# Graph networks: the first aggregates of networks two and three with 127 instead of 128 weight columns

**Trace summary.** How to read it: one execution, slowest core, us unless ns; L and a number is a source line. 1 busy time by engine, 2 the same in 40 slices (tenths; PEclk the granted TensorE clock), 3 DMA queues, 4 the chain that set the end, 5 groups by cost and what they waited for, 6 DMA issues and landing times.

```text
span 713.7 us, 9963 instructions
## 1 busy us (share of the span) xinstructions
PE 703.6 (99%) x4224; PEld 533.9 (75%) x4224; DVE 305.0 (43%) x532; ACT 275.4 (39%) x453; POOL 115.9 (16%) x113
## 2 busy tenths in 40 slices
PE   7999999999999999999999999999999999999997
PEld 2468888887656888888665788888855588888886
DVE  4784214415657313232665622242275652133214
ACT  5654214414554312432545422253255452124212
POOL 0262002000346000100125400100023520010000
PEclk9999999999999999999999999999999999999999
DMA  9634000001605100000340700000043000000000
GB/s 364 221 123 159 1 1 0 1 1 28 238 16 212 69 1 1 1 1 0 118 149 16 281 1 1 0 1 1 1 138 143 3 0 1 1 1 1 1 0 31
DMA packets 10236, 41.50 MB, mean 58 GB/s; under 512 B 2256, under 2 KB 3152, under 8 KB 6096
## 3 DMA queue, kind: packets, MB, share of 16 engines
q1 hardware_dynamic: 10192, 40.87, 15.7%
HBM read 38.77 MB, written 2.10 MB: 57 GB/s over the span
## 4 chain that ended last, share of the span: by engine, by line
PE 96%; DMA 2%; DVE 1%; ACT 1%; issue 0%; SPq 0%; DVEq 0%
PE agg L1046 69%; PE agg L1005 7%; PE agg L888 4%; PE den L888 4%; PE agg L1018 4%; PE den L875 3%; PE den L862 2%; DMA raw<-adj_t 2%; PE agg L1063 1%; PE den L904 1%; DVE a_lo L652 1%; PE agg L916 1%; PE den L916 0%; ACT a_hi L468 0%; ACT node_in L582 0%
## 5 line engine op out<-in xcount | busy, mean ns | idle before, releaser
L1046 PE MATMUL agg<-a_hi,stat 128*128 128x512 f32 x1056 | 334.7, 393 | 0.0
L1046 PEld LDWEIGHTS agg<-a_hi,stat 128*128 128x128 f32 x1056 | 195.8, 188 | 47.2 <-issue 8.1
L1046 PE MATMUL agg<-a_lo,stat 128*128 128x512 f32 x560 | 219.1, 391 | 0.0
L1046 PEld LDWEIGHTS agg<-a_lo,stat 128*128 128x128 f32 x560 | 105.1, 188 | 25.0 <-issue 3.2
L503 ACT ACTIVATE work<-agg 128x512 f32<-128x512 f32 x70 | 41.8, 597 | 178.0 <-PE agg L1046 177.9
L1046 PE MATMUL agg<-a_hi,xstat 128*128 128x512 f32 x256 | 101.1, 395 | 0.0
L1046 PE MATMUL agg<-a_lo,xstat 128*128 128x512 f32 x256 | 100.5, 392 | 0.0
L652 DVE TENSOR_TENSOR a_lo<-raw,a_hi 128x2048 fp32r<-128x2048 f32 x32 | 72.9, 2288 | 26.4 <-ACT a_hi L468 26.2
L675 DVE TENSOR_TENSOR work<-den,const 128x512 f32<-128x512 f32 x32 | 22.2, 692 | 142.1 <-PE den L888 142.1
L423 POOL TENSOR_TENSOR xn<-xn,spare 128x512 f32<-128x512 f32 x16 | 36.0, 2249 | 273.9 <-DVE xstat L658 273.9
L575 ACT ACTIVATE stat<-work 128x512 fp32r<-128x512 f32 x64 | 40.5, 632 | 87.8 <-DVE work L675 87.8
(11 more groups left out here) (89 smaller groups left out, 610.1 us busy)
## 6 DMA issues: line engine op xcount, KB each, us to landing
raw<-adj_t SPq DMA_DIRECT2D x32, 1024.0 KB, 5.9
x_in<-x SPq DMA_DIRECT2D x8, 256.0 KB, 5.6
node_in<-x_feat SPq DMA_DIRECT2D x14, 128.0 KB, 6.0
out<-spare SPq DMA_DIRECT2D x7, 256.0 KB, 2.0
const<-consts SPq DMA_DIRECT2D x1, 704.0 KB, 5.9
spare<-weights SPq DMA_DIRECT2D x1, 192.0 KB, 2.7
const<-consts SPq DMA_DIRECT2D x1, 129.0 KB, 10.6
work<-weights SPq DMA_DIRECT2D x1, 128.0 KB, 3.3
```

The lines of the kernel that those rows point to most:

```text
L1046: ins = nc.tensor.matmul(agg[s][:, cols(h)], stationary[:, c, at], src[s][:, c, cols(h)], start=(c == 0 and i == 0), stop=(c == CH - 1 and ...
```

**Starting point.**

| | before |
|---|---|
| median of 3 runs | 715.49 us (715.08 to 715.88) |
| the profiled execution's own time | 715.52 us |
| its span in the profile | 713.7 us |
| PE busy | 703.6 us (99%), 4224 matmuls |
| PEld busy | 533.9 us (75%), 4224 weight loads |
| DVE, ACT, POOL busy | 305.0, 275.4, 115.9 us |
| mean granted TensorE clock | 0.999 |
| PE's share of the chain that ended last | 96% |

**Task.**

```python
def _gcn_layer(h, adj, W, b):
    msg = h @ W + b
    agg = jnp.einsum('bij,bjd->bid', adj, msg)
    return jax.nn.relu(agg)

x = _layernorm(x + _L0_gnn_ref(...))   # one aggregate of h, tanh layer
x = _layernorm(x + _L1_gnn_ref(...))   # adj @ (x @ weight) + bias
x = _layernorm(x + _L2_gnn_ref(...))   # embed, three layers of adj @ (h @ Wl + bl) with relu, projection
x = _layernorm(x + _L3_gnn_ref(...))   # three _gcn_layer, projection
return x
```

**Change tried.** The matmuls of k = 2 and k = 5 read columns 0 to 126 of the stationary and write partitions 0 to 126 of `agg`. The copy of `agg` to `feat_hi` takes the same 127 partitions. Partition 127 of `feat_hi` is then not written, so VectorE clears `feat_hi`'s last 32 partitions once at the start, and ScalarE waits for that before its first `fill`.

```diff
+        feat_cleared = sem("feat_cleared")
...
-                    nc.scalar.activation(feat_hi[:, cols(h)], agg[s][:, cols(h)], ACT.Copy).then_inc(feat_hi_ready, 1)
+                    nc.scalar.activation(feat_hi[0:P - 1, cols(h)], agg[s][0:P - 1, cols(h)], ACT.Copy).then_inc(feat_hi_ready, 1)
...
                     act.wait_ge(w_ready, 1)
+                    act.wait_ge(feat_cleared, 1)
...
             nc.vector.memset(ln_q[0][:], 0.0).then_inc(y_masked, 3)
+            nc.vector.memset(feat_hi[3 * P // 4:, :].bitcast(F32), 0.0).then_inc(feat_cleared, 1)
             dve.wait_ge(x_loaded[0], 16)
...
+                width = P - 1 if k in SUMMED_K else P
                 last = len(terms) - 1
...
-                    ins = nc.tensor.matmul(agg[s][:, cols(h)], stationary[:, c, at], src[s][:, c, cols(h)],
+                    ins = nc.tensor.matmul(agg[s][0:width, cols(h)], stationary[:, c, at][:, 0:width], src[s][:, c, cols(h)],
                                            start=(c == 0 and i == 0), stop=(c == CH - 1 and i == last))
```

**Effect.** New time over old: 1.0026, so close to no change.

| | before | after |
|---|---|---|
| median of 10 runs each, on the same chips | 715.45 us | 717.36 us |
| lowest to highest | 715.08 to 716.68 | 716.37 to 718.49 |
| ratio | | 1.0026, 95% interval 1.0018 to 1.0034 |
| span in the profile | 713.7 us | 716.7 us |
| PE busy | 703.6 us | 706.0 us |

The kernel became slower by 0.26%, 1.9 us. Forecast was 711.0 us.

The account below looks back on a forecast made before the run. TensorE, busy 99% of the span, was taken to bound the kernel; 8 to 12 ns less on each of 512 matmuls, 4.1 to 6.1 us, slightly likelier than no change, led to 711.0 us, range 708.8 to 717.5.

Parts of the forecast that it names:

- TensorE sets the time, and only the distance between matmuls counts: Whole kernel: TensorE is busy 99% of the span at full clock, so only the distance between matmuls counts, 512 of them changed.
- The copies, the clearing memset and the wait cost nothing: Off the path: the memset runs once on idle VectorE, and copying 127 partitions costs what 128 do.
- 12 ns of each fp32r matmul might belong to the load of 128 columns: The 512 changed matmuls: 127 columns save 8 ns each, 4.1 us, or all 12 ns, 6.1 us; faster by over 0.2%: 0.48.
- The comparison with f32 matmuls: Half-wide f32 matmuls: 107 ns expected for 128 columns, 111 measured, so 4 ns over, against 12 ns in fp32r.
- The loads' own records: Weight loads last 188 ns in fp32r and 191 in f32: no faster path to lose, which speaks for no change, chance 0.34.
- a load that no longer hides: Loads of 127 columns go a slower way; 40 ns stick out, 512 x 40 = 20 us added, about 736 us; slower: 0.18.

Follow-up runs that it names:

- run 231: No run label: "run" is a verb here; behind the narrow block the kernel before has distances of 231, 235, 229, 232, 231 and then 227 ns.

**Why the prediction was wrong.**

**The main cause.** The change made the kernel 1.9 us slower (717.36 against 715.45 us, ratio 1.0026) because a stream of weight loads and fp32r matmuls of 512 moving columns lies, from one start to the next, at one of two steady distances, 227 or 233 ns. After TensorE has done a block of other matmuls, which stand in the middle of each stage, the stream often starts with the longer one. At 128 weight columns it falls back to 227 ns within about eight matmuls; at 127 it stays at 233 until some later block brings it back. 291 of the 512 changed matmuls lay at 232 to 235 ns, 29 in the kernel before, and 262 x 6.7 ns = 1.8 us. With 128 columns only in the first matmul of each stage and in the 8 or 16 behind its first block, and 127 in the other 304, the kernel took 715.69 us against 715.76 us: the same as before. So leaving out the 128th column costs nothing by itself; what was lost is the falling back.

**TensorE sets the time, and only the distance between matmuls counts.** Right. The distances that start at the 512 changed matmuls grew by 1.7 us in all, and the kernel's time by 1.9 us.

**The copies, the clearing memset and the wait cost nothing.** Right: with them alone, and all matmuls at 128 columns, the ratio was 0.9992 (0.9983 to 1.0002).

**12 ns of each fp32r matmul might belong to the load of 128 columns and shrink to the 4 ns of the f32 matmuls, so that the kernel gains 4.1 to 6.1 us.** This is the step that failed: nothing of it came, and the distance grew instead. A part that doesn't depend on the moving columns is there, 227 ns for 512 of them against 120 for 256, which leaves 13 ns, but it doesn't shrink with the load: at 96 weight columns the record of a load was 161 instead of 188 ns long, and the matmuls lay 230 ns apart; no width came below 227 ns. The comparison with f32 matmuls changed several things at once, the type and with it the number of moving columns and of instructions, and couldn't tell the type from the load. The loads' own records, 188 ns in fp32r and 191 in f32, already spoke against a special path for 128 columns; that was seen and given too little weight. The Trainium skill, "TensorE: Matmul & The Clock Gate", section on weight-path perf modes, has a fast weight load for 128 weights of a type other than FP32. If fp32r counted as such a type, the load should by that rule have become longer at 127 columns; here it went from 188 to 187 ns, so these traces show no such path being lost.

**If slower, a load that no longer hides adds 40 ns to each of 512 matmuls, 736 us.** The side was named, with a chance of 0.18 for a slower kernel; the mechanism wasn't. The records of the loads got shorter, 187 instead of 188 ns; what grew was the distance of the matmuls, by 6.7 ns in about half of them. That 717.36 us still lies within the stated 708.8 to 717.5 us is luck: no term of the forecast led there. The prediction averaged ten matmuls, 228 ns, and took them for a steady stretch. They stand right behind the narrow block (16 f32 matmuls of 64 columns) and are the very place where the stream settles: behind it the distances of the kernel before run 231, 235, 229, 232, 231 and only then 227. The second distance was in the trace and was averaged away.

The Trainium skill, "TensorE: Matmul & The Clock Gate", section "Back-to-back issue gap", says that the spacing of pairs of load and matmul is set by both operations together. The traces fit this but don't show it: the spacing changed with the weight columns, and these set the load and the outputs of the matmul alike. The section's measured figure for such pairs with 512 moving columns, about 131 ns, doesn't hold for this kernel, where the traces show 227 and 233 ns. Its figure for a lone warm matmul of 512 columns is about 216 ns; no steady stretch of aggregates here came to it.

**What stays open.** Why 128 and 124 columns fall back and 127, 126, 125 and 120 do not, and why 112 and 96 settle between the two. Which distance a block leaves behind isn't explained either. With nearly all aggregates at 127 columns (720.0 us, ratio 1.0056) whole stretches of 48 matmuls stayed at 233 ns after a block of full-width f32 matmuls (message layers), and others were at 227 ns after a narrow block, so the kind of block alone doesn't decide. The distance ahead of the block goes into it, for one kind at least: at 127 columns each of the 43 blocks of message layers in the traces swapped the distance, from 233 to 227 ns or from 227 to 233. No run was made to test that, and for narrow blocks and lift blocks no rule was found.

**What to carry to other kernels.**

Leaving out a column of weights bought nothing here, where the loads overlap the matmuls; even 32 columns fewer didn't bring the distance below 227 ns. In a kernel that TensorE bounds, look at the distance between starts in a long stream, and at how it settles after each block of another kind; 6.7 ns in 262 matmuls were 1.8 us here, and busy times and record lengths hide it. A mean taken right behind such a block mixes settling and steady matmuls. When a term could belong to either of two causes, find rows that differ in one of them alone before it is put into a sum.

**What the runs showed that was not expected.**

- The same matmul with 127 weight columns has two steady distances, 227 and 233 ns, and holds either for up to 48 matmuls.
- A shorter weight load can make the stream slower: 233 ns at 120 columns with a load of 181 ns, against 227 ns at 128 with one of 188 ns.
- Eight matmuls at 128 columns are enough to bring a stream back to 227 ns, and matmuls of 127 columns that follow keep it until the next block.
- At 127 columns a block of 8 full-width f32 matmuls (16 records) swapped the distance each of 43 times: 233 ns became 227 ns 34 times, 227 ns became 233 ns 9 times.
